# Silu of the second expert layer from the table on both tiles, idle matmuls placed step by step, and a new merged order

**Profiler page.** The page is one execution under the profiler, slowest core; times in us unless marked ns, Lnnn a source line. Parts: engine busy times, 40 slices in busy tenths (PEclk is TensorE's granted clock), DMA queues, the critical chain, the costliest instruction groups (busy, mean ns, idle before and its releaser), DMA issues.

```text
span 129.0 us, 3261 instructions; the slowest of 8 cores (124.9 to 129.0 us)
## 1 busy us (share of the span) xinstructions
PE 113.1 (88%) x1185; PEld 87.4 (68%) x1185; DVE 85.7 (66%) x313; ACT 58.0 (45%) x184; POOL 43.5 (34%) x73
## 2 busy tenths in 40 slices
PE   6949999999999999999999999997199797999950
PEld 2327555577568979999969745862186594999950
DVE  0037369685445458448469578788855789999992
ACT  3012442966655826123519437944932432943100
POOL 7130779942460995000000500037382335000011
PEclk9995999999999999999999999999755569999999
DMA  3999999999300000000000000000000000000001
GB/s 61 233 277 309 292 382 333 333 348 356 124 3 0 5 0 0 5 0 0 5 0 0 8 0 0 5 0 3 0 0 5 0 0 0 0 8 0 0 5 41
DMA packets 2336, 10.12 MB, mean 78 GB/s; under 512 B 392, under 2 KB 784, under 8 KB 1424
## 3 DMA queue, kind: packets, MB, share of 16 engines
q1 hardware_dynamic: 1888, 9.08, 21.7%
q10 hardware_dynamic: 432, 0.83, 2.3%
HBM read 9.78 MB, written 0.13 MB: 77 GB/s over the span
## 4 chain that ended last, share of the span: by engine, by line
PE 60%; issue 12%; DVE 11%; ACT 6%; DMA 6%; POOL 2%; POOLq 0%; SPq 0%; DVEq 0%; ACTq 0%
PE bank_x L592 8%; PE bank_c L592 8%; DMA cs<-in_ctx 6%; PE bank_a L499 4%; PE bank_b L534 3%; PE bank_c L384 3%; PE bank_a L394 3%; PE bank_a L387 3%; PE bank_b L387 2%; PE bank_a L388 2%; PE bank_a L389 2%; PE bank_x L384 2%; PE bank_b L389 2%; PE bank_b L388 2%; DVE head L859 2%
## 5 line engine op out<-in xcount | busy, mean ns | idle before, releaser
L1187 POOL TENSOR_TENSOR rstd<-ve,half 128x1 f32<-128x1 f32 x10 | 5.7, 568 | 61.7 <-DVE ve L852 61.7
L1174 POOL TENSOR_TENSOR wup<-wmix,wup 128x512 f16<-128x512 f32 x16 | 18.5, 1155 | 0.9
L394 PE MATMUL bank_a<-idle 128*128 128x512 f16 x40 | 16.7, 468 | 1.2 <-DVE idle L1148 1.2
L592 PE MATMUL bank_c<-wmix,h 128*128 128x128 f32 x96 | 13.8, 280 | 0.0
L592 PE MATMUL bank_x<-wmix,h 128*128 128x128 f32 x96 | 13.7, 280 | 0.0
L387 PE MATMUL bank_a<-x,wup 128*128 128x128 f16 x64 | 12.8, 231 | 0.7 <-DVE h L996 0.4
L981 DVE TENSOR_SCALAR h<-bank_b,head 128x128 f32<-128x128 f32 x32 | 9.8, 345 | 4.7 <-PE bank_b L389 3.7
L389 PE MATMUL bank_a<-x,wup 128*128 128x128 f16 x64 | 12.8, 231 | 0.0
L388 PE MATMUL bank_a<-x,wup 128*128 128x128 f16 x64 | 12.8, 231 | 0.0
L766 ACT ACTIVATE h<-bank_a,head 128x128 f32<-128x128 f32 x32 | 9.7, 368 | 5.9 <-PE bank_x L592 3.0
L387 PE MATMUL bank_b<-x,wup 128*128 128x128 f16 x64 | 12.3, 225 | 0.0
(11 more groups left out here) (219 smaller groups left out, 278.1 us busy)
## 6 DMA issues: line engine op xcount, KB each, us to landing
wmix<-in_wmix SPq DMA_DIRECT2D x7, 1024.0 KB, 18.1
watt<-in_watt SPq DMA_DIRECT2D x1, 900.0 KB, 12.8
watt<-in_watt ACTq DMA_DIRECT2D x1, 520.0 KB, 9.1
head<-in_head SPq DMA_DIRECT2D x1, 286.0 KB, 5.0
watt<-in_watt ACTq DMA_DIRECT2D x1, 256.0 KB, 6.1
watt<-in_watt SPq DMA_DIRECT2D x1, 256.0 KB, 8.5
cs<-in_ctx SPq DMA_DIRECT2D x1, 128.0 KB, 7.3
out<-head SPq DMA_DIRECT2D x2, 64.0 KB, 1.6
```

The source lines that it names most:

```text
L394: mm(banks[x][i][:], idle[:, 0:P], idle[:], start=True, stop=True)
L592: last = mm(y_slot(i, e), h32[:, i, c % HIDDEN], wmix32[:, at:at + D], start=c % inner == 0, stop=c % inner == inner - 1)
L1174: g.tensor_tensor(wup[:, 1, to], wmix32[:, at], wup[:, 0, to], ALU.subtract).then_inc(*wup_lo.done(n))
```

**Timings so far.**

- time, median of 2 runs: 129.89 us (129.83 to 129.96)
- the profiled execution's own time: 130.91 us
- its span, slowest core (core 3): 129.0 us
- spans of all cores: 124.9 to 129.0 us
- mean granted clock by core: 0.916 to 0.946
- busy TensorE / VectorE / ScalarE / GpSimd: 113.1 / 85.7 / 58.0 / 43.5 us

**Computes.**

```python
x = ln(x + attn_rope(x))                 # one head                          a=0
x = ln(x + xattn(x, ctx))                # 16 heads of 8, output product     m=0
x = ln(x + ffn0(x))                      # one-head attention (a=1), then 8 experts, relu, inner 512, softmax gates
x = ln(x + local_attn(x))                # 16 heads of 8                     m=1
x = ln(x + xattn1(x, ctx))               # 16 heads of 8, ln, + gelu(O @ Wo + bo), ln    m=2
x = ln(x + ffn1(x))                      # 8 experts, inner 256, the two best of them weighted by dense_w:
#   h = silu(x @ w_gate[e].T) * (x @ w_up[e].T);  out += dense_w[:, e] * (h @ w_down[e].T)
```

**Change tried.** Three things change together. Silu of both tiles comes from the table, so tile 0's extra product on VectorE and its factor 0.5 go. The idle matmuls get a number for each tile and more places where they may stand (`v1.0`, `o1.0`, `m2.s0`, `m2.w0` and so on): 13 in tile 1 after the scores of attention m=2, 9 in tile 1 after its output product, and none or fewer at most other steps. ScalarE's table loads go from four to five in the woven part, and the order strings of all four engines are written anew.

```diff
-CLOCK = {"start": 10, "x0T": 1, "v0": 1, "o0": 1, "xT": 1, "s": 0, "oT": 1, "w": 1, "v1": 1, "o1": 1, "zT": 1, "x6T": 1}
-
-TABLES = ("gelu_and_others", "exp_and_others", "gelu_and_others", "silu_and_others", )
+CLOCK = {"start": (10, 0), "x0T": (1, 1), "m0.pT1": (1, 0), "m0.oT": (0, 1), "v1.0": (3, 0), "o1.0": (2, 0),
+        "m1.pT1": (1, 0), "m1.q": (0, 2), "m2.q": (1, 1), "m2.xT": (0, 1), "m2.oT": (2, 2), "m2.s0": (0, 13),
+        "m2.pT1": (0, 1), "x6T": (2, 0), "m2.o0": (0, 1), "m2.w0": (0, 9)}
+
+TABLES = ("gelu_and_others", "natural_log_exp_and_others", "silu_and_others", "gelu_and_others", "silu_and_others", )
 WEAVE = {
...
-        "00111011000101111100uu10111uuuu00uu1u1u1uv1vuvvuuvvvv11vvvvuuvv0011v0v0110101",
...
+        "110000000111111111111100000000010uu0uu11111110uuuu01uu11111111uuvv11vvuuvvvvuuvvvv11vvvv01101"
...
-        "1011111010000110t0t1111100h1t1hhh1h10tkkhkhk1kkkhk",
...
+        "1011111010000110t0t1111100thh1t1thh10h1hkkkk1hkhkkk",
...
+def silu_by_table(i):
+
+    return True
...
+            def idles(i, step):
+                return CLOCK.get(step, (0, 0))[i]
+
             def keep_clock(step, i, x="a"):
 
-                for _ in range(CLOCK[step]):
+                for _ in range(idles(i, step)):
                     mm(banks[x][i][:], idle[:, 0:P], idle[:], start=True, stop=True)
...
-                keep_clock("s", i, "c")
+                for n in range(5):
+                    if idles(i, f"m{m}.s{n}"):
+                        first_copies_done()
+                        keep_clock(f"m{m}.s{n}", i, "c")
+                    yield
+                first_copies_done()
                 yield from transposed(0)
+                keep_clock(f"m{m}.pT0", i, "x")
+                yield
                 yield from transposed(1)
+                keep_clock(f"m{m}.pT1", i, "b")
+                yield
...
-                keep_clock("w", i)
-                yield
+                for n in range(8 if m == 2 else 4):
+                    keep_clock(f"m{m}.w{n}", i)
+                    yield
...
-                    if i:
+                    if silu_by_table(i):
                         if F1 * e >= HIDDEN:
                             act.wait_ge(*used_after(i, (1, F1 * (e + 1) - 1 - HIDDEN)))
                         go(h32[:, i, own].rearrange("p k t -> p (k t)"), at_bank("ab"[e % 2], i, 0, 2 * P), ACT.Silu).then_inc(*squashed[i].done(e))
...
-                    if i == 0:
+                    if not silu_by_table(i):
                         stt(hidden, half_silu[:, e % 2 * 2:e % 2 * 2 + 2].rearrange("p k t -> p (k t)"), 1.0, at_bank("ab"[e % 2], i, 0, 2 * P),
                             ALU.add, ALU.mult).then_inc(*half_linked.done(e))
                         dve.wait_ge(*half_linked.after(e))
...
-                scale = 1.0 if i else 0.5
+                scale = 1.0 if silu_by_table(i) else 0.5
```

More of the change, by code:

```diff
@@ L105 @@
+TABLES = ("gelu_and_others", "natural_log_exp_and_others", "silu_and_others", "gelu_and_others", "silu_and_others", )
 WEAVE = {
     "tensor":
-        "0001c100010d01c1000d01010dc011d11d111000000100100111100101001100100110011uuuu101u1u11uu11vvvuvuu"
-        "vvu0v0v0000000uuv000000u1vuv1v101110011vvvv00101110001111110000001010100011010001011111111010010"
-        "00111011000101111100uu10111uuuu00uu1u1u1uv1vuvvuuvvvv11vvvvuuvv0011v0v0110101",
+        "00011c0d10d10000d001111dc1100000d0000c0111110111111000000000000011111101110001100111111000001100"
+        "00000111110000000111uu1111uu11uu1111100uuvvvvuu0vvuuvv0v0000000000011uuvv001uu1v011010111vvvv000"
+        "001100111000011111000000000000011111000011001110000010000111111110111111111000000110000000111110"
+        "111110000000111111111111100000000010uu0uu11111110uuuu01uu11111111uuvv11vvuuvvvvuuvvvv11vvvv01101"
+        "0101001",
@@ L110 @@
     "scalar":
-        "01000dc10c0101d11d10d00001101110010000110111hhhh11hhhh0kkkkkk0hhhhk1khh1hhkkkk0k0k0k0k0000010100"
-        "1011111010000110t0t1111100h1t1hhh1h10tkkhkhk1kkkhk",
+        "010d01d0c1d100cd0111000001111010100100010111hh1hh1hhh0hkkkkkkk0khhhh1hh1hhkkkk00kk0kk00000010100"
+        "1011111010000110t0t1111100thh1t1thh10h1hkkkk1hkhkkk",
     "vector":
-        "00c01001ccd1d1d1c0000d1101101100100r1010011hhh10h11hhhhkkkk00kk0hk10h1h0h0k00h1hhh01kkkk100k10k1"
-        "10k01k001101010011111001010010100101110110010101g1ghgggg1h1g1h1hg1ghjgjgjkjkgjgjgjgjkjkjhjkjjgj0"
@@ L116 @@
-        "j0jk101hk0101h1010k10101",
+        "0c010d1dd010cc11c000d0110111010101001001011rhh1hh100hkhhhkkk00h0k0h0hk01kkh101hhh0h1kk0kk10k1101"
+        "kk001k001101010011111100010010100011110110010101g1ghhggg1g11hh1ggg1ghghjkjgjkjjgjkjkjjjgjgjkjkjj"
+        "gj0101kh1010h1k001100101",
     "gpsimd":
-        "01ssscsdssscsdss0ss1ss10sssssssss1s100ss010sss1s1s1s01",
+        "10scsd0sssssss1ss0ssssssssdss1ss1sscss0s10010s1s11ss01",
 }
@@ L454, in single @@
                 yield
+                for n in range(3):
+                    if idles(i, f"v{a}.{n}"):
+                        pe.wait_ge(*act_did[i].after(f"v{a}"))
+                        keep_clock(f"v{a}.{n}", i)
+                    yield
                 pe.wait_ge(*act_did[i].after(f"v{a}"))
-                keep_clock(f"v{a}", i)
-                yield
                 pe.wait_ge(*act_did[i].after(f"p{a}"))
                 transpose(at_bank("a", i, 2 * P)[0:SEQ], p1[:, i]).then_inc(*pe_did[i].done(f"pT{a}"))
+                yield
+                keep_clock(f"pT{a}", i, "x")
                 yield
@@ L466, in single @@
                 yield
-                keep_clock(f"o{a}", i)
-                yield
+                for n in range(4):
+                    keep_clock(f"o{a}.{n}", i)
+                    yield
             def mha(i, m, normed):
@@ L473, in mha @@
                 yield
-                keep_clock("xT", i)
+                keep_clock(f"m{m}.xT", i)
                 yield
@@ L481, in mha @@
                     mm(at_bank("c", i), xT[:, i], weight("m2q"), start=True, stop=True).then_inc(*pe_did[i].done("m2.qt"))
+                yield
+                keep_clock(f"m{m}.q", i)
                 yield
@@ L538, in attend, with first_copies_done @@
                     yield
[L540 to L545, removed]
-                keep_clock("s", i, "c")
+                def first_copies_done():
+                    if m == 1:
+                        pe.wait_ge(*act_did[i].after("m1.v"))
+                    else:
+                        pe.wait_ge(*(dve_did[i].after("m2.qt") if m else ctx_dve[i].after("v2")))
+                    if m == 0 and i:
+                        pe.wait_ge(*vo_dve.after("row"))
+                for n in range(5):
+                    if idles(i, f"m{m}.s{n}"):
+                        first_copies_done()
+                        keep_clock(f"m{m}.s{n}", i, "c")
+                    yield
+                first_copies_done()
                 yield from transposed(0)
+                keep_clock(f"m{m}.pT0", i, "x")
+                yield
                 yield from transposed(1)
+                keep_clock(f"m{m}.pT1", i, "b")
+                yield
                 yield from attend(0)
@@ L554, in mha @@
                 yield
+                for n in range(4 if m == 2 else 2):
+                    keep_clock(f"m{m}.o{n}", i)
+                    yield
                 pe.wait_ge(*dve_did[i].after("la" if m == 2 else f"m{m}.o"))
@@ L557, in mha @@
                 yield
-                keep_clock("oT", i)
+                keep_clock(f"m{m}.oT", i)
                 yield
@@ L643, in tile @@
                 yield
-                keep_clock("xT", i)
+                keep_clock("x2T", i)
                 yield
@@ L657, in tile @@
                 yield from downs(i, 0)
+                for n in range(4):
+                    keep_clock(f"y0.{n}", i)
+                    yield
                 pe.wait_ge(watt_in[3], 16)
```

**Forecast.** Bound by a latency chain at TensorE's lower clock between about 92 and 106 us, then by full VectorE and TensorE from 110. 2.7 + 1.3 + 0.7 - 0.3 = 4.4 us, discounted to 3.8: 126.1 us, range 123.2 to 128.8.

**After the run.** Change in run time: -3.9%.

The changed kernel takes 125.5 us (median of 11 runs, 124.41 to 126.92). The kernel before, run beside it, takes 130.31 us (10 runs). The ratio is 0.9605, 95% interval 0.9564 to 0.9646: 4% or about 5.1 us less. The profiled execution took 125.49 us, and its slowest core, core 2, has a span of 123.7 us (129.0 before).

A forecast was written before the change was run, and what follows sets the result against it.

The forecast's parts named there:

- clock: Tile 1 after attention m=2: if the clock holds, TensorE pieces at 93 to 97 us halve, 2.7 us saved with Gelu's.
- Silu: Tile 1's norms and the full stretch behind: table Silu takes 3.3 us off VectorE, of which 1.3 us counts.
- middle: In the middle, some idle products leave a full TensorE, saving about 0.7 us.
- a table load: ScalarE gets one more load, off VectorE's path, costing at most some tenths; 0.3 us in the sum.
- risks: Discount from 4.4 to 3.8 us: the end has other limits; early stages lose fillers and may see the clock fall.
- the first third: Early stages lose fillers and may see the clock fall there; part of the discount from 4.4 to 3.8 us.
- The other way to go: Idle products fail to hold the clock or it falls twice early; 9 x 0.43 = 3.9 us; ends near 131 us.

**Why the forecast came true, and which steps of it missed.**

The forecast was 126.1 us (123.2 to 128.8), and the kernel takes 125.5 us, 4% less than before (ratio 0.9605). The direction and the main mechanism were right. The size came out partly by luck: the forecast summed savings of 2.7 (clock), 1.3 (Silu) and 0.7 us (middle), took off 0.3 for a table load and 0.6 for risks, and so had 3.8 us. In the spans the clock gave 2.3, the Silu with the new order 1.0, the middle nothing, and the first third, which the forecast held only as a risk, 2.2 us: the unforeseen gain made up for what the others fell short.

**The main cause is TensorE's clock in tile 1's wait.** Before, TensorE had no work for 3.13 us while VectorE and ScalarE did the softmax of attention m=2 in tile 1, and it was granted 1.2 GHz from about 92 to 106 us, on the chain of transposes and small products that leads to the last layer. 13 idle products fill that wait and end 0.33 us before the work arrives. Between the Gelus of the two tiles the slowest core took 12.8 us before and 10.5 us after. Put alone into the kernel before, the 13 gave the same 10.5 us and a ratio of 0.9852, 1.9 us; with them and the 9 later ones taken out of the changed kernel, this stretch went to 13.5 us, the profiled execution from 125.49 to 128.56 us, and the median of six runs was 131.01 us, no better than the kernel before (130.34). In the trace of that kernel the clock fell a second time on one core, in the last layer, which took 22.4 us there instead of 19.8. The forecast counted 2.7 us for this, from halving the TensorE pieces between 93 and 97 us and some tenths behind; 2.3 us between the Gelus is near it. The Trainium skill, "TensorE: Matmul & The Clock Gate", Part 1, says that the slow clock is the default and activity releases it, from 1.2 to 2.4 GHz; the two levels 0.50 and 1.00, and the stretches of 0.50 behind those in which TensorE was busy 3.52 of 6 us (kernel before) and 0.90 of 4 us (without the idle products), agree.

**The table Silu: right place, but not without the order.** The forecast counted 1.3 of the 3.3 us that leave VectorE: two products inside tile 1's norms, and a little of the full stretch behind. Going back to the tanh form in the changed kernel cost 1.5 us (ratio 0.9723 for 0.9605); in the spans it is 1.5 us ahead of tile 1's last layer and 0.3 us in the full stretch, where TensorE is busy 6.00 of 6.00 us. Two products of 0.41 us stood ahead of the norm's last step, and without them that step also comes before GpSimd's 1.16 us subtraction and takes 0.61 us instead of 1.02. What the forecast missed is that this hangs on the order. In the old order the table Silu gave nothing (0.9974 alone; with the 13 idle products 0.989, for 0.9852 with these alone), and in the trace of the latter VectorE waited 0.41 us for a Silu behind a table load of 1.28 us and 0.32 us for GpSimd, where the extra products had stood. The forecast put that load off VectorE's path: in the changed kernel it is, in the old order it was not. The Trainium skill, "ScalarE: Activation LUTs", "What ACT_TABLE_LOAD costs", gives 1.283 us for the load and 1.38 us of draining on top, 2.66 us in all; that trace agrees with the first and shows the next activation 1.29 us after the load began (101.24, 102.53), and the measurement decides.

**The middle: 0.7 us forecast, nothing measured in the whole.** Taking idle products out of a full TensorE was to give 0.7 us. From tile 1's input of the first expert layer to tile 0's Gelu it took 49.3 us before and 49.4 after. Two runs show that the saving itself is real: with the early idle products cut in the kernel before this stretch took 48.8 to 48.9 us on all cores, and with the old ones put back into the changed kernel 49.8 to 49.9. So they are worth 0.4 to 0.5 us in either order, and something else in the changed kernel takes as much back; the steps were not taken apart.

**The first third: the wrong sign.** The forecast took something off for it, since idle products that fill waits go there. It gained 2.2 us on the slowest core. The risk itself is real: with fewer idle products there in the old order the clock fell to 1.2 GHz from 14 to 38 us on the slowest core, and the kernel took 135.58 us beside 131.04. But the new order changed more than that: with the old idle products put back into the changed kernel 1.85 of the 2.25 us (median core, ScalarE's first copy to tile 1's input of the first expert layer) stayed, and the ratio was 0.9634. So the order carries most of it. One thing it does shows in every core's trace: tile 1's first residual sum follows tile 0's by 2.8 us instead of 5.0. Which exchange of steps does that was not taken apart.

**The other way to go** in the forecast was that the idle products fail to hold the clock and then cost 3.9 us for the 9 alone. The clock held, with means of 0.978 to 1.000 by core. Without the 9 the ratio was 0.9595 (0.9506 to 0.9685), so within about 1% they neither cost nor gain time; in the trace without them the clock fell behind 100 us, which cost 0.6 us on the slowest core.

In spans the account is 2.3 us for the clock, 1.0 us for Silu and order behind tile 1's Gelu, 2.2 us for the first third (whose end scatters from 37.7 to 41.4 us over the cores of the kernel before), and -0.2 us elsewhere: 5.3 us.

**What to carry to other kernels.**

A wait of TensorE can cost what comes behind it, here 2.3 us: look for the stretch at the lower clock, find the wait before it, and fill that wait with idle products that end just before the awaited work, instead of one product at every step. Work taken off an engine pays only where its product stood ahead of something awaited, so look in the timeline for what stands before the last norm, before counting instructions in a stretch that another engine fills. Where an order is fixed by hand, cutting out fillers and changing the order can't be judged apart: the same cut gained 0.4 us up to the first expert layer in the new order, and in the old one it let the clock fall on four of eight cores and the median rise by 4.5 us.

**What the runs showed of the hardware that was not expected.**

An 8-column product of VectorE, 0.17 us elsewhere, took 1.07 us, and a 128-column TENSOR_SCALAR 1.02 to 1.17 us instead of 0.34 to 0.61, each time beside GpSimd's 128x512 subtraction of 1.15 to 1.16 us and ending within 0.1 us of it. The 8-column product in the changed kernel, core 2 (ns, min/median/max):

```profile
L1059 DVE TENSOR_TENSOR gw<-gw,gm x4: 167/168/1074, 98.2 to 109.6; 128x8 f32<-128x8 f32 x4
```

The Trainium skill, "SBUF — State Buffer", "Terms", says that VectorE and GpSimd share a pair of ports as an exclusive lock held for the whole instruction; the ends that agree fit this. That the lock is the cause was not tried. Leftover work of GpSimd is not free where a step of VectorE on the chain can fall beside it.

The same kernel falls to the lower clock at different moments on different cores: without the 22 idle products the leg from tile 0's Gelu to tile 1's fp16 copy was 17.2 us on one core and 18.3 us on another, and with fewer early idle products in the old order four cores kept 2.4 GHz from 8 us to the end of the first third and four did not. The slowest core sets the time, so a wait that costs nothing on most cores can still be worth filling.
